# A four-layer graph network on one core: two gather passes fetch each edge tile once into a ring of 64 places, and the third pass alternates two score banks

## The chip, the cores and the metric

The kernel runs on one core of a Trainium2 chip. The metric is the device time in microseconds, the median of the runs. The profile is of one execution, taken by the hardware profiler. TensorE has two clock levels, 1.2 and 2.4 GHz; the profile shows the granted clock as a share of the upper one.

## What is computed

The inputs are 12500 nodes with 128 features and 200000 edges (src, dst), sorted by dst. Four graph layers follow each other with residuals and norms between them. What matters here is how a layer reads edges. Layer 0 is two passes of this form (each has its own weights):

```python
xl = x @ Wl + bl
xr = x @ Wr + br
xj = xl[src]
e = leaky_relu(xj + xr[dst], 0.2)
logits = e @ att
m = segment_max(logits, dst)
ex = exp(logits - m[dst])
denom = segment_sum(ex, dst)
out = segment_sum(ex[:, None] / (denom[dst] + 1e-16) * xj, dst) + bias
```

Layer 1 is done by source (a pass that scatters), layer 2 gathers a row and its score (the third gather pass), and layer 3 is a gather pass with eight heads.

## The kernel before, in words

**Tiles and steps.** Edges are laid out in tiles of 128 (one edge per partition), nodes in 98 blocks of 128. A step is a pair of one edge tile and one block of destination nodes that it touches; since the edges are sorted, a tile that crosses the border of a block is two steps or more. There are S = 1664 steps, NG = 104 groups of G = 16, and a group is four chunks (CH) of four steps. All data of a group sits in one of U = 4 slots: the rows gathered (`rows`), indices and offsets (`edge_sb`), one-hot rows (`oh_rows`), step rows (`step_sb`) and the offsets of the steps' node blocks (`row_sb`). The tables that fill these slots are made once, in the preparation (`dve_prep`, `dve_prep_rows`, `sp_prep`, `pe_prep`), and saved to DRAM.

**Stages in order.** Preparation with the first dense stage, gather pass E0 (table gather_a), a dense stage, pass E1 (gather_b), a dense stage, the source pass S1 (`*_sources`), a dense stage, gather pass E2 (the third, gather_s, `vector` is False: the score is one number per node), a dense stage, pass E3 (gather_c, eight heads), a dense stage. During E1, SyncE also issues 64 zeroing transfers for the scatter tables (L670).

**A gather pass, by engine.** Every engine has its own program, written out by hand, that runs a `turn` per group; a turn handles the group now, the group one before and the group two before. The loops unroll U = 4 turns.

- SyncE (`sp_edges`, L656): when the sums of the group four before are added (L661), it loads the four tables of a group (L663, L664, L665, L667).
- GpSimd (`pool_edges`, L674): for each step one indirect DMA gathers 128 rows into the slot (L685). It holds for the tables, for the block sums of the slot's last use (L682), and for the scores of the step LEAD = 10 before (L684). A tile that is two steps is gathered twice.
- TensorE (`pe_edges`, L690): at the start of a turn it loads 16 block offsets from `row_sb` into registers (`offsets`, L650). For each chunk of the group now (`side`, L706) it waits for the chunk's four gathers and multiplies, per step, the transposed one-hot with the node block at a register address (L718) and the identity with the gathered rows (L719). In the third pass it makes one column of scores per step instead (L721) into bank 2. Then come the distances for the next one-hots (L703), the sums of the group two before (`block_sums`, L723: L734 multiplies a weighted one-hot with the gathered rows), one small transpose of the softmax chain (L770 to L788), and the distances by edge (L743).
- ScalarE (`act_edges`, L799): L857 multiplies the scores by the slope, L807 makes one-hots by node, L843 takes the exponential, L821 makes weighted one-hots by edge.
- VectorE (`dve_edges`, L870): L890, L897 and L903 end the scores, L933 adds the block sums into `agg` at a register address, and the scans and small operations between them are the running maximum. In the third pass L1077 adds the scores of bank 2 to the gathered score, and TensorE's first chunk of the next group waits for it (L712).

**What sets the order.** A `wait_ge` against a constant or a loop value is a wait of the engine's sequencer or of the instruction itself; `hold_ge` is a wait that is followed by an increment of an anchor semaphore. Within an engine all is in order of the program. The lines that decide when a chunk of scores starts:

```python
w.wait_ge(L.onehot_t.at(it, c))
if L.vector:
    w.wait_ge(L.gat[c].at(it))
    w.wait_ge(L.larger.at(it, c - 2) if c >= 2 else L.larger.at(it, c + 2, lag=1))
elif c == 0:
    w.wait_ge(L.score.at(it, lag=1))
```

In the table of rows, an engine's name with a q (PEldq, SPq) is its sequencer, and a sequencer instruction is not counted as busy time. FUSED_REGOPS and ALU_OP are register arithmetic, TENSOR_LOAD loads registers from SBUF, EVENT_SEMAPHORE waits or increments. An fp32 matmul of 128 columns stands as two MATMUL and two LDWEIGHTS instructions.

## Time and profile before

| | |
|---|---|
| median of 3 runs | 14942.71 us (14898.92 to 14956.18) |
| profiled execution, first to last instruction (span) | 12937.2 us |
| profiled execution, its own time by the runs' clock | not recorded |
| PE busy / mean granted clock | 10759.5 us (83%) / 0.774 |
| DVE, ACT, POOL busy | 7923.7, 5625.6, 9422.6 us |
| L685 gathers, four passes | 4 x 1664, 943 to 947 ns at least and in the median |
| DMA, mean | 58 GB/s |

A reader of this profile has to keep in mind that the span is 2005.5 us shorter than the median of the runs, and that shares over the whole span mix eleven stages with different limits. The slices of the page show it: the granted clock is 0.9 in the first, second and last gather pass, about 0.65 in the source pass and 0.5 in the third gather pass.

### The profile page before, as it was taken

Reading aid. Unit: us, or ns where it says so; the run is one execution under the profiler, and the core shown is the slowest. Engines: PE = TensorE matmul, PEld = TensorE weight load, DVE = VectorE, ACT = ScalarE, POOL = GpSimd, SP = SyncE. Lnnn points to the kernel's source line nnn. Section 1 sums busy time; section 2 is a strip of 40 time slices with the busy share of each in tenths; the row PEclk is TensorE's granted clock in tenths of the full one; section 3 lists DMA queues with packets and bytes.
Section 4 is the critical chain, followed back from the end, with each engine's and each line's share of the span. In section 5 each row is a group of like instructions: output and inputs, shape, how many; then the busy total and the mean of one; then the engine's idle time right before and its main releaser. Section 6 shows DMA issues by size and latency. Waiting matters only on the chain.

```text
span 12937.2 us, 281212 instructions
## 1 busy us (share of the span) xinstructions
PE 10759.5 (83%) x62317; PEld 8677.3 (67%) x62317; DVE 7923.7 (61%) x29130; ACT 5625.6 (43%) x14105; POOL 9422.6 (73%) x8593
## 2 busy tenths in 40 slices
PE   5888887788888888888888886999999878888886
PEld 4666666666666666666666665777777656666664
DVE  7666666666666665555555555333333468888887
ACT  1555555455555553333333335344444553333334
POOL 3777777577777758888888885777777447777775
PEclk7999999899999966666666667555555689999997
DMA  3222222422222224444444445222222222222222
GB/s 96 55 55 55 55 55 55 131 66 55 55 55 55 55 43 39 39 39 39 39 39 39 39 40 130 57 56 55 55 55 55 55 67 62 62 63 62 62 63 61
DMA packets 808952, 748.00 MB, mean 58 GB/s; under 512 B 264685, under 2 KB 691174, under 8 KB 808254
## 3 DMA queue, kind: packets, MB, share of 16 engines
q0 software_dynamic: 453440, 550.05, 23.8%
q1 hardware_dynamic: 354814, 191.38, 5.6%
q14 instruction: 594, 4.87, 0.1%
q8 instruction: 104, 1.70, 0.1%
HBM read 548.62 MB, written 192.13 MB: 57 GB/s over the span
## 4 chain that ended last, share of the span: by engine, by line
PE 48%; issue 11%; DMA 10%; DVE 7%; POOL 3%; ACT 2%; DVEq 1%; POOLq 0%; SPq 0%; ACTq 0%
PE bank L734 12%; DMA scatter_s<-dst_side 7%; PE bank L718 6%; PE bank L721 6%; PE bank L719 5%; PE bank L1194 4%; PE bank L1200 3%; PE bank L1209 2%; DMA rows<-gather_c,edge_sb 2%; PE bank L703 2%; PE bank L743 2%; POOL rows L685 2%; POOL scatter_s L1161 1%; DVE dst_side L1287 1%; PE bank L1203 1%
## 5 line engine op out<-in xcount | busy, mean ns | idle before, releaser
L1161 POOL DMA_INDIRECT scatter_s<-dst_side x1664 | 2568.7, 1544 | 554.2 <-issue 283.5
L821 ACT ACTIVATE oh_e<-bank,weight,minus_w 128x128 f32<-128x128 f32 x4992 | 1879.1, 456 | 1439.0 <-PE bank L743 1372.4
L933 DVE SCALAR_TENSOR_TENSOR agg<-agg,rescale,bank 128x130 f32 x4992 | 1681.8, 337 | 1302.3 <-PE bank L734 1074.6
L719 PE MATMUL bank<-rows,ident 128*128 128x128 f32 x9984 | 2138.3, 300 | 0.0
L685 POOL DMA_INDIRECT rows<-gather_b,edge_sb x1664 | 1623.5, 976 | 608.9 <-issue 327.6
L685 POOL DMA_INDIRECT rows<-gather_c,edge_sb x1664 | 1678.9, 1009 | 529.1 <-issue 337.5
L685 POOL DMA_INDIRECT rows<-gather_a,edge_sb x1664 | 1622.9, 975 | 555.3 <-issue 321.7
L685 POOL DMA_INDIRECT rows<-gather_s,edge_sb x1664 | 1574.0, 946 | 571.9 <-issue 378.8
L734 PE MATMUL bank<-rows,oh_e 128*128 128x130 f32 x9984 | 1869.5, 343 | 34.3 <-DVE agg L933 17.8
L734 PEld LDWEIGHTS bank<-rows,oh_e 128*128 128x128 f32 x9984 | 1603.1, 242 | 244.3 <-issue 210.0
L857 ACT ACTIVATE lrelu<-bank 128x512 f32<-128x512 f32 x1248 | 745.6, 597 | 2336.9 <-PE bank L719 2302.7
L719 PEld LDWEIGHTS bank<-rows,ident 128*128 128x128 f32 x9984 | 1720.5, 216 | 0.0
L718 PE MATMUL bank<-dst_side,hT 128*128 x4992 | 1111.4, 307 | 615.9 <-issue 460.2
L718 PE MATMUL bank<-dst_side,oh_t 128*128 x4992 | 1152.1, 317 | 473.9 <-issue 297.6
L718 PEld LDWEIGHTS bank<-dst_side,hT 128*128 128x128 f32 x4992 | 829.8, 209 | 715.8 <-issue 703.8
L718 PEld LDWEIGHTS bank<-dst_side,oh_t 128*128 128x128 f32 x4992 | 868.0, 218 | 573.6 <-issue 558.1
L1279 DVE SCALAR_TENSOR_TENSOR dst_side<-iota,edge_sb,bank 128x98 f32<-128x98 f32 x1664 | 432.2, 314 | 1139.0 <-PE bank L1200 1138.6
L1194 PE MATMUL bank<-rows,dst_side 128*128 128x130 f32 x3328 | 797.2, 409 | 294.8 <-DVE dst_side L1270 287.7
L890 DVE TENSOR_TENSOR lrelu<-lrelu,bank 128x512 f32<-128x512 f32 x1248 | 849.7, 681 | 311.4 <-ACT lrelu L857 285.7
L1194 PEld LDWEIGHTS bank<-rows,dst_side 128*128 128x128 f32 x3328 | 673.6, 288 | 537.8 <-DVE dst_side L1270 336.8
L703 PE MATMUL bank<-oh_rows,oh_w 5*128 5x512 bf16 x1664 | 761.1, 457 | 121.0 <-ACT oh_t L807 81.6
L897 DVE TENSOR_TENSOR lrelu<-lrelu,att 128x512 f32<-128x512 f32 x1248 | 838.6, 672 | 1.8
(345 smaller groups left out, 18972.2 us busy)
## 6 DMA issues: line engine op xcount, KB each, us to landing
rows<-gather_a,edge_sb POOLq DMA_INDIRECT x1664
rows<-gather_b,edge_sb POOLq DMA_INDIRECT x1664
scatter_s<-dst_side POOLq DMA_INDIRECT x1664, 3.3
rows<-gather_s,edge_sb POOLq DMA_INDIRECT x1664
rows<-gather_c,edge_sb POOLq DMA_INDIRECT x1664
rows<-scatter_s SPq DMA_DIRECT2D x56, 455.0 KB, 6.2
scatter_s<-zeros SPq DMA_DIRECT2D x64, 390.0 KB
edge_sb<-edge_tab SPq DMA_DIRECT2D x520, 40.0 KB
```

Source lines behind the costliest of these rows:

```text
L685: e.indirect_dma_start(rows[:, u, g, 0:L.width], None, L.src_rows, bass.IndirectOffsetOnAxis(ap=edge_sb[:, u, g:g + 1].bitcast(I32), axis= ...
L703: e.matmul(bank[0][:, :], oh_w[:, :], oh_rows[:, it.slot(lag), c * CH * P:(c + 1) * CH * P], start=True, stop=True).then_inc(L.dist.sem, 1)
L718: e.matmul(o, oh, dst_flat[:, bass.ds(at[g], P)], start=True, stop=False)
L719: e.matmul(o, ident[:, :], rows[:, it.slot(), g, 0:P], start=False, stop=True).then_inc(L.side.sem, 1)
L721: e.matmul(bank[2][:, g:g + 1], oh, dst_flat[:, bass.ds(at[g], 1)], start=True, stop=True).then_inc(L.side.sem, 1)
L734: ins = e.matmul(sum_bank(g)[:, (g % 2) * AW:(g % 2) * AW + L.aw], oh_e[:, g % 8, :], r, start=True, stop=True)
L821: e.activation(oh_e[:, g % 8, :], bank[7][:, (g % CH) * P:(g % CH + 1) * P], ACT.Relu, bias=weight[:, it.slot(2, 2), g:g + 1], scale=minus ...
L890: e.tensor_tensor(lrelu[:, c % 2, :], lrelu[:, c % 2, :], bank[2 + c % 2][:, :], ALU.max).then_inc(L.larger.sem, 1)
L897: e.tensor_tensor(x3, x3, view(att[:, :], [(0, CH), (1, P)]), ALU.mult).then_inc(L.scored.sem, 1)
L933: e.scalar_tensor_tensor(old, old, rescale[:, it.slot(2, 2), g:g + 1], sum_bank(g)[:, (g % 2) * AW:(g % 2) * AW + L.aw], ALU.mult, ALU.add ...
L1161: e.indirect_dma_start(scatter_s[k], bass.IndirectOffsetOnAxis(ap=S_.target[:, it.slot(1), g:g + 1], axis=0), S_.summed[:, g % 8, :], None ...
L1194: e.matmul(bank[6 + h % 2][:, (g % 2) * XW:(g % 2 + 1) * XW], S_.same[:, g % 8, :], rows[:, v, g, :], start=True, stop=True).then_inc(S_.b ...
```

## The change

The first two gather passes (E0, E1) no longer gather per step. The edge tiles are numbered, TT = 1568 of them are gathered once each, in order, into a ring of RING = 64 places in the same buffer. New tables tell the place of each step's tile: in `row_sb`, per half group, 8 node offsets, 8 ring places for the scores now, 8 ring places for the sums two groups back, and 2 counts of tiles that must have landed. TensorE loads these 26 words at the start of each half group and reads the gathered rows at register addresses, in the score matmul and in the sums. GpSimd runs over tiles (`pool_tiles`) and holds once per four tiles for a permission. SyncE (`sp_tiles`) gives the permissions, after block sums have freed the places by a count from a register, loads the indices of a group of tiles, and announces each landed tile, looking 9 tiles back; TensorE waits for that announced count against a register. The four table loads of a group are issued by ScalarE, at the start of its turn, for the group after. In E1 the zeroing transfers go out one per tile. The preparation makes and saves the new tables. The other gather passes load their block offsets in two halves, and the third pass writes its scores into banks 2 and 3 in turn and waits for the scores of two groups before, not one.

```diff
+RING = U * G
+QUAD = 4
+SIGNAL_LAG = 9
...
+def tile_turns(eng, n, depth, turn):
+    peel = RING + n % RING
+    for t in range(peel):
+        turn(Turn(t, None, RING))
+    with eng.Fori(0, (n - peel) // RING) as j:
+        for t in range(RING):
+            turn(Turn(peel + t, j, RING))
+    for t in range(n, n + depth):
+        turn(Turn(t, None, RING))
...
+    NGT = -(-(S - NB + 1) // G)
+    TT = NGT * G
+    NGX = NGT + 2
+    TW = G + QUAD
...
+        def half_at(e, it, h):
+            lo = G + h * HROW
+            if not it.runs(0, NG):
+                return None, None, places(e, mybir.EngineType.PE, it, 2, lo + HG, lo + 2 * HG, (RING - 1) * XW), None
+            v = places(e, mybir.EngineType.PE, it, 0, lo, lo + HROW, (NB - 1) * P)
+            slots = [x.with_bounds(min_val=0, max_val=(RING - 1) * XW) for x in v[HG:3 * HG]]
+            return v[0:HG], slots[0:HG], slots[HG:], [nc.s_assert_within(x, 1, TT) for x in v[3 * HG:]]
...
+        def sp_tiles(e, L):
+            w = On(e, anchor)
+            needs = {}
+            def index(it):
+                u, i = it.slot(), it.number()
+                e.dma_start(tile_idx[:, u, :], tile_tab[bass.ds(i, 1), :, :].rearrange("o p k -> (o p) k")).then_inc(L.index_in.sem(it), 16)
+            def turn(it):
+                if it.runs(SIGNAL_LAG, TT):
+                    w.wait_ge(L.rows_in.at(it, lag=SIGNAL_LAG))
+                    e.sem_inc(L.landed.sem, 1)
+                if not it.runs(0, TT):
+                    return
+                full = it.n >= RING
+                if it.n % G == 0:
+                    w.hold_ge(L.index_in.at(tile_group(it)))
+                    index(tile_group(it, 2))
+                    if full:
+                        _, v = nc.values_load_multi_w_load_instructions(
+                            tile_idx[0:1, tile_group(it).slot(), G:TW], engines=[mybir.EngineType.SP], min_val=0, max_val=S // CH)
+                        needs["now"] = v
+                if it.n % QUAD == 0:
+                    if full:
+                        w.hold_ge((L.block.sem, needs["now"][it.n % G // QUAD] + L.block.base))
+                    e.sem_inc(L.go.sem, 1)
+                if it.j is None:
+                    for table, z0, z1 in L.zeroing[it.n:it.n + 1]:
+                        e.dma_start(...).then_inc(L.zeroed, 16)
+            for i in range(U):
+                step_tables(e, L, Turn(i))
+            index(Turn(0))
+            index(Turn(1))
+            tile_turns(e, TT, SIGNAL_LAG, turn)
...
+        def pool_tiles(e, L):
+            w = On(e, anchor)
+            w.wait_ge(L.opened.at(0))
+            def turn(it):
+                if it.n % QUAD == 0:
+                    w.hold_ge(L.go.at(tile_quad(it)))
+                slot = it.slot(0, RING)
+                e.indirect_dma_start(pool_rows[:, slot * XW:slot * XW + L.width], None, L.src_rows,
+                                     bass.IndirectOffsetOnAxis(ap=tile_idx[:, slot // G, slot % G:slot % G + 1], axis=0)
+                                     ).then_inc(L.rows_in.sem(it), 16)
+            tile_turns(e, TT, 0, turn)
...
-            def side(it, c, at):
+            def side(it, c, at, where, need):
                 w.wait_ge(L.onehot_t.at(it, c))
+                if L.by_tile:
+                    w.hold_ge((L.landed.sem, need[c % 2]))
+                elif L.vector:
+                    w.wait_ge(L.gat[c].at(it))
                 if L.vector:
-                    w.wait_ge(L.gat[c].at(it))
                     w.wait_ge(L.larger.at(it, c - 2) if c >= 2 else L.larger.at(it, c + 2, lag=1))
                 elif c == 0:
-                    w.wait_ge(L.score.at(it, lag=1))
+                    w.wait_ge(L.score.at(it, lag=2))
...
-                        e.matmul(o, oh, dst_flat[:, bass.ds(at[g], P)], start=True, stop=False)
-                        e.matmul(o, ident[:, :], rows[:, it.slot(), g, 0:P], start=False, stop=True).then_inc(L.side.sem, 1)
+                        e.matmul(o, oh, dst_flat[:, bass.ds(at[f], P)], start=True, stop=False)
+                        r = pool_rows[:, bass.ds(where[f], P)] if L.by_tile else rows[:, it.slot(), g, 0:P]
+                        e.matmul(o, ident[:, :], r, start=False, stop=True).then_inc(L.side.sem, 1)
                     else:
-                        e.matmul(bank[2][:, g:g + 1], oh, dst_flat[:, bass.ds(at[g], 1)], start=True, stop=True).then_inc(L.side.sem, 1)
+                        e.matmul(bank[2 + it.slot(0, 2)][:, g:g + 1], oh, dst_flat[:, bass.ds(at[f], 1)], start=True, stop=True).then_inc(L.side.sem, 1)
...
+                if L.by_tile and it.runs(-1, NG) and (it.j is not None or it.n + 1 >= U):
+                    ahead = Turn(it.n + 1, it.j)
+                    w.hold_ge(L.edist.at(it, NCH - 1, lag=U - 1))
+                    w.hold_ge(L.acc.at(it, 0, lag=U - 1))
+                    w.hold_ge(L.tab.at(ahead, lag=U))
+                    step_tables(e, L, ahead)
```

The last part stands in ScalarE's turn; `block_sums` reads its rows at `pool_rows[:, bass.ds(where[g % HG], XW)]` in the same way. In the preparation the diff adds a load of the sources, their conversion to float (1664 columns), 13 transposes into banks 4 to 7, four copies out of them, some ten small operations for the new words of the tables, and one more table that is saved.

## Rows read from the trace of the kernel before

**Rows 1.** Windows view, one stretch of the first and one of the third gather pass.
```profile
core 0: us, PE busy (x) PEld busy (x) DVE busy (x) ACT busy (x) POOL busy (x), PEclk, DMA share, GB/s
300.00:2340.00 2040.00, 1650.05 (x12038) 1373.55 (x12036) 1374.64 (x4175) 1080.35 (x2684) 1554.58 (x1593) 0.94 0.21 55
...
8120.00:10160.00 2040.00, 1934.61 (x8835) 1594.10 (x8835) 786.49 (x3174) 838.71 (x2278) 1513.37 (x1600) 0.50 0.25 56
```

**Rows 2.** Source view of L685: count, ns min/median/max, first and last start in us.
```profile
L685 POOL DMA_INDIRECT rows<-gather_a,edge_sb x1664: 943/947/1764, 217.9 to 2346.9; - x185
L685 POOL DMA_INDIRECT rows<-gather_b,edge_sb x1664: 941/947/1762, 2449.6 to 4579.3; - x185
```

**Rows 3.** Timeline of GpSimd in the preparation: start us, length us, instruction, idle before.
```profile
51.07 0.95 POOL L403 DMA_INDIRECT dst_side<-in_dst_dram,tcoli  x1 [0.30 <-issue]
52.32 0.95 POOL L403 DMA_INDIRECT dst_side<-in_dst_dram,tcoli  x1 [0.31 <-issue]
```

**Rows 4.** Timeline of TensorE and GpSimd around one chunk of the second pass.
```profile
3017.29 0.95 POOL L685 DMA_INDIRECT rows<-gather_b,edge_sb  x1 [0.30 <-PE bank L719]
...
3018.46 0.38 PE L743 MATMUL bank<-oh_w,oh_rows 5*128 5x128 bf16 x4
...
3020.03 0.48 PE L718 MATMUL bank<-dst_side,hT 128*128 x2 [1.19 <-issue]
```

**Rows 5.** Groups by line, 300 to 2340 us: busy us, mean ns, idle before.
```profile
L718 PE MATMUL bank<-dst_side,oh_t 128*128 x1593 | 363.3, 314 | 168.1 <-issue 139.5 <-DMA rows<-gather_a,edge_sb 15.0 <-DVE lrelu L890 12.8
L718 PE MATMUL bank<-dst_side,hT 128*128 x1590 | 351.2, 305 | 210.4 <-issue 210.2
```

**Rows 6.** Source views of TensorE's sequencer: loads (whole run), others in one group.
```profile
L651 PEldq TENSOR_LOAD <-row_sb x520: 1101/1105/3375, 218.6 to 12704.5; - x174
...
L718 PEldq FUSED_REGOPS  x4: 37/37/37, 3009.5 to 3009.9; - x4
...
L718 PEldq FUSED_REGOPS  x16: 37/37/37, 3009.5 to 3025.2; - x16
...
L138 PEldq ALU_OP  x20: 32/32/32, 3010.0 to 3026.0; - x20
L138 PEldq EVENT_SEMAPHORE  x12: 51/51/3190, 3010.2 to 3029.8; - x12
...
L145 PEldq EVENT_SEMAPHORE  x7: 51/51/51, 3011.4 to 3026.9; - x7
```

**Rows 7.** Timeline of SyncE's queue and GpSimd at the starts of passes one and two.
```profile
214.49 0.35 SPq L663 DMA_DIRECT2D edge_sb<-edge_tab  x1
...
217.88 0.95 POOL L685 DMA_INDIRECT rows<-gather_a,edge_sb  x1 [48.21 <-DMA step_sb<-step_tab]
...
220.13 0.32 SPq L667 DMA_DIRECT2D step_sb<-step_tab  x1
...
2447.48 7.28 SPq L670 DMA_DIRECT2D scatter_s<-zeros  x9
```

**Rows 8.** Source views of three lines of the preparation.
```profile
L475 DVE SCALAR_TENSOR_TENSOR dst_side<-dst_side,rows,ones x13: 1950/1951/1953, 14.4 to 38.3; 128x1663 f32<-128x1663 f32 x13
...
L587 DVE CAST agg<-bank x13: 291/292/293, 52.5 to 189.4; 128x128 int32<-128x128 f32 x13
...
L442 PE MATMUL bank<-ident,rows x13: 299/308/448, 51.5 to 188.9; 128*128 128x128 f32 x13
```

**Rows 9.** Timeline of TensorE over one group of the third pass.
```profile
9005.62 0.60 PE L703 MATMUL bank<-oh_rows,oh_w 5*128 5x512 bf16 x1 [0.77 <-ACT oh_t L807]
9006.46 1.86 PE L721 MATMUL bank<-dst_side,oh_t 128*128 x8 [0.23 <-DVE logit L1077]
...
9026.89 1.86 PE L721 MATMUL bank<-dst_side,oh_t 128*128 x8 [0.17 <-DVE logit L1077]
```

184 lines of the change are left out of this document (126 added, 58 removed).

## The prediction

> **What bounds the kernel now.** I first read the windows view for two long stretches, one in the first gather pass and one in the third [rows 1]. In the first pass TensorE's array is busy 1650.05 of 2040 us at a granted clock of 0.94, VectorE 1374.64, GpSimd 1554.58. No engine looks full. Then the rows of the gathers [rows 2]: the 1664 gathers of the first pass start between 217.9 and 2346.9 us, so one every (2346.9 - 217.9) / 1663 = 1.280 us, and the second pass has the same pace. Two gathers of the preparation, issued back to back with no wait between them, stand 1.25 us apart, 0.95 busy and 0.30 that is nobody's wait [rows 3]. So GpSimd in the passes runs at what a gather costs, and "busy 76%" hides an engine that has no free time. Third, who waits for it: in the chain of one chunk (four steps) the last gather that it needs ends at 3018.24, the array has finished everything before at 3018.84, and the chunk's first matmul starts at 3020.03, 1.79 us after the gather's end and after 1.19 us of idle array [rows 4]. Grouped, the array is idle 168.1 + 210.4 = 378.5 us before L718 in 2040 us [rows 5]; a group of 16 steps takes 16 x 1.280 = 20.48 us, so 99.6 groups, 3.80 us each. The bound of passes one and two is the number of gathers times 1.28 us. The third pass differs: the granted clock is 0.50, the lower level of 1.2 GHz, and the array is busy 1934.61 of 2040 us [rows 1]; TensorE bounds it, with GpSimd just behind.
>
> **Gathers removed.** The table has 1664 steps, a tile that crosses a block border is a step twice, and each step gathers. The change gathers tiles: ceil((1664 - 98 + 1) / 16) x 16 = 1568. At 1.280 us [rows 2] 96 fewer gathers are 122.9 us per pass, 245.8 us for two. The holds before each gather become one in four; I give this nothing, because the gathers without any hold have the same 0.30 us gap [rows 3]. The excess over 1.25 us (47 us per pass) I let shrink with the count only.
>
> **Does TensorE follow?** GpSimd's new pace is 1568 x 1.280 / 104 = 19.30 us per group, so of the array's 3.80 us there remain 2.62. Against that stand new instructions of its sequencer. In one group it now runs 16 address computations for L718, 20 + 12 register and wait instructions of L138, 7 holds of L145 and one register load [rows 6]. Address computations follow each other by some 0.12 us although they show 37 ns (four within 3009.5 to 3009.9). Added are 32 address computations (L719's and L734's tiles), four waits against a register of about two instructions each, and a second load. That is (56 + 40) x 0.125 = 12.0 us plus loads. A load of 16 words took 1.105 us; two of 26 words are no row, so between 2 x 1.1 = 2.2 (price by instruction) and 52 x 0.069 = 3.6 us (price by word); I take 2.9, halfway, since no row has another size. Sum 14.9 us, at most 15.6, under 19.3. This work runs ahead of the array, and L718 has had a register address all along at the array's full pace. What can be exposed is the load in the middle of a group, after the last matmul of a chunk, and the extra waits: above, 1.8 + 4 x 0.25 = 2.8 us against 2.62 of room; below, nothing, and not less, since nothing is taken from that place. I take half. So cost nothing, covered by the wait for the gather; without that cover 1.4 us per group.
> The new wait on TensorE is for a landing that SyncE announces. Behind it stand the chunk's score matmuls and then the sums by L734, for which VectorE's L933 waits; the hop adds some tenths to the 1.79 us and shifts the pass by that once. On SyncE the announcements, the permissions for GpSimd, the index loads and, in pass two, the zeroing transfers stand in one line behind each landing. SyncE looks 9 tiles back, 11.5 us, against 1.79 us of landing, so its permission to gather should be there in time; the ring lets GpSimd run some 30 tiles ahead of the scores where it had 10.
> The Trainium skill, page "Runtime: NRT & Kernel Launch" (section Instruction fetch mechanics) states about 200 ns per register for such a load, even in bulk. The trace does not agree: by that rule 16 registers would be 3.2 us where this trace has 1.105, and 52 would be 10.4 us (an estimate by that page of the Trainium skill); it is a rival below.
>
> **Moved and added.** The four table loads go from SyncE's queue to ScalarE's, 1.5 us of issue per group at the start of its turn (16 issues with their address work take 6.0 us) [rows 7]. ScalarE is busy 1080.35 of 2040 us [rows 1], and behind the loads and their three holds (for things a turn old or more) stand the exponential and the first one-hot activations, which L734 needs only after a chunk of scores. They are issued one turn ahead instead of four groups ahead, some 10 us before TensorE reads them: nothing. If that cover failed, TensorE would wait for the tables' landing, at most 3.4 us per group (first issue to first gather at the pass's start) [rows 7]. At the start of a pass 16 table loads now go ahead of the first index load: 12/16 x 6.0 us + 0.8 for the index and the permission = 5.3 us later; 6 in the second pass, where issues are slower; 12 together, between 0 and 20. The 64 zeroing transfers of pass two cost SyncE 7.28 / 9 = 0.81 us each [rows 7]; one per tile leaves 0.47 us for the rest of a tile's work: between 0 and 30 us, I take 5.
> Preparation: a conversion of 1664 columns (1.95 us by L475), four copies of up to 512 columns (4 x 4 x 0.29 = 4.7 at most), a dozen small operations at about 0.2 us, 13 transposes that TensorE waits out [rows 8]. VectorE sets the end there: 5 to 15 us, I take 8.
>
> **Third pass.** A group takes 9026.89 - 9006.46 = 20.43 us. Before its first score chunk the array waits 0.23 and 0.17 us for the scores of the group before (L1077), which the second bank takes away [rows 9]; the 0.77 us before the second L703 waits for ScalarE and stays. 104 x 0.20 = 21 us. The register load is split in two, +1.1 us of a sequencer that is ahead of an array at half clock: nothing. Bounds: nothing (the wait reappears at ScalarE), and 104 x (20.43 - 16 x 1.25) = 45 us, where GpSimd's gathers end it. I take 21, the wait's own row.
>
> **Sum.** -245.8 - 21 + 12 + 5 + 8 = -241.8 us, on a profiled span of 12937.2 us. No time of that execution other than its span is shown; the runs' median is 14942.7, 2005.5 us above. I take that part as unchanged: 14942.7 - 242 = 14701, rounded 14700 (-1.6%). If the rows were stretched in the runs like the total (1.155), it would be 14663.
>
> **Rivals.**
> (a) TensorE follows, but not fully: the exposed 2.8 us and a hold from VectorE's additions make 19.9 us per group. For it: the room is 2.62 us and my upper bound larger. Saved 0.58 x 208 = 121 us; total 14943 - 121 - 21 + 25 = 14826.
> (b) Slower: TensorE's sequencer becomes the bound. Place: between the last matmul of a chunk and the next L718. Price, if all is exposed: 32 x 0.125 + 4 x 0.25 + the second load 1.1 = 6.1 us on the array's own 20.48 - 3.80 = 16.68, so 22.8 us. It decides from 3.80 us exposed. +2.3 x 208 = +478, total about 15420; half way past the point, 15200. Against it: 15.6 us of sequencer work fit into 19.3.
> (c) A load costs by the word and far more than its row says. It decides when the two loads take 20.48 - 12.0 = 8.5 us, as the sequencer then needs the group's whole time. At 10 us, nine times the row, 22.0 us per group, +1.5 x 208 = +316, total 15260. Against: 1.105 us for 16 words [rows 6].
> By the rule of the Trainium skill's page named above, 10.4 us would make it 22.4 us per group and some 15340 in all, an estimate by that page; the trace does not agree, with a third of what the rule gives for 16 words.
> (d) The change doesn't do what it says: SyncE's in-order landings, index loads and a register load once per 16 tiles hold GpSimd back by the 0.08 us per gather that would undo it (1.36 against 1.28). Nothing in the rows prices a load on SyncE. Total 14943 - 21 + 25 = 14947.
>
> **How the numbers follow.** Forecast 0.66, (a) 0.12, (b) 0.09, (c) 0.02, (d) 0.11. A measurement of this kernel can tell about 0.5% (75 us) from no change; forecast and (a) lie beyond it: faster 0.78, same 0.11, slower 0.11. The range: downward the stretched sum with the third pass's 45 us, 14943 - (246 + 45 - 15) x 1.155 = 14624; upward past (a) to 14890, which leaves out (b), (c), (d) and little of the rest, 0.22.
>
> **What would show it.** Right: 1568 gathers per pass of gather_a and gather_b at 1.28 us, first to last 2006 us instead of 2129; idle array before L718 near 2.6 us per group; third-pass group at 20.2 us. Wrong: gathers with gaps over 0.30 us released by SyncE (d) or by TensorE's block sums (a, b); loads of TensorE over 1.8 us (c); L718 chunks starting well over 2 us after the gather.

## The result and the profile after

The kernel after took 15855.93 us (median of 4 runs, 15833.76 to 15881.46) against 14935.04 us (14898.92 to 14956.18), a ratio of 1.0621 with the interval 1.0602 to 1.064: slower, by over 900 us, where some 240 us less were forecast. In a later series both were measured again beside each other: 15847.98 against 15086.65 us, ratio 1.0501 (1.048 to 1.0523). Ratios leave out two single executions that lie far above all others of their kernel, 25460.62 us in two_banks and 18983.86 us in half_gathers, for which no trace was taken.

The page of the profiled execution after, its span and first rows:

```profile
span 15848.5 us, 291298 instructions
...
PE 11653.7 (74%) x62330; PEld 9413.2 (59%) x62330; DVE 7929.2 (50%) x29144; ACT 5582.6 (35%) x14105; POOL 9220.0 (58%) x8401
```

Span and time of this execution (15850.32 us) are 2 us apart. For the kernel before, 2005.5 us lay between the profiled execution and the median of the runs. The windows view of after, for stretches of the first and of the third pass with gathers, answers to [rows 1]:

```profile
core 0: us, PE busy (x) PEld busy (x) DVE busy (x) ACT busy (x) POOL busy (x), PEclk, DMA share, GB/s
300.00:2900.00 2600.00, 1747.30 (x10638) 1458.98 (x10639) 1218.39 (x3689) 946.90 (x2371) 1296.61 (x1322) 0.76 0.15 36
10240.00:12280.00 2040.00, 1580.20 (x7124) 1291.19 (x7125) 635.38 (x2564) 677.47 (x1844) 1207.59 (x1280) 0.50 0.21 44
```

No engine is busy beyond 78% of either stretch, where in [rows 1] GpSimd with its gaps, and in the third pass TensorE at 95%, filled the time. The source views of the gathers (L813 in the ring passes, L829 in the other two) answer to [rows 2]:

```profile
L813 POOL DMA_INDIRECT rows<-gather_a,tile_idx x1568: 938/944/1718, 237.3 to 3274.2; - x196
L813 POOL DMA_INDIRECT rows<-gather_b,tile_idx x1568: 938/944/1642, 3420.1 to 6423.8; - x196
...
  SPq L791: 2300.7, 529
```
```profile
L829 POOL DMA_INDIRECT rows<-gather_s,edge_sb x1664: 938/944/1067, 9963.9 to 12607.8; - x185
```

The 96 gathers per pass are gone as foreseen (1568), and one still takes 0.944 us. But the pass lasts 3036.9 us from first to last gather, not 2006: a group of 16 steps takes 3036.9 / 104 = 29.2 us, and GpSimd stands idle for SyncE's permission ("SPq L791", 2300.7 us in the two passes). TensorE hardly waits for SyncE's announcements (L777); the waits view from 300 to 2900 us has one such wait (us in total, times, longest):

```profile
PE bank L866 <- SPq L777: 1.0, 1, 1.0
```

The third pass, hardly changed, went from 20.4 to 2643.9 / 104 = 25.4 us per group. Two things needed an explanation: the passes that the change touches, and the one that it hardly touches.

The first view that explains something is the source view of TensorE's register loads (L725), first over much of the first pass, then over one group of it, then over one group of the third pass. Its columns are ns minimum, median, maximum, then first and last start in us:

```profile
L725 PEldq TENSOR_LOAD <-row_sb x198: 2100/3483/6167, 325.2 to 3196.9; - x198
...
L725 PEldq TENSOR_LOAD <-row_sb x2: 2105/4124/6144, 1011.0 to 1026.4; - x2
...
L725 PEldq TENSOR_LOAD <-row_sb x2: 592/1270/1947, 11011.3 to 11012.0; - x2
```

A group has two loads of 26 words, and they are not alike: 6.14 us for one, 2.11 us for the other. In the third pass the two loads of 8 words take 0.59 and 1.95 us. In [rows 6] one load of 16 words took 1.105 us. The slow one always fetches the second half of the table row, which begins at byte 168; the first half begins at byte 64. What it does to TensorE stands in the timeline of the same group (start, length, instruction, idle time before and its releaser):

```profile
1009.86 2.10 PE L886 MATMUL bank<-rows,oh_e 128*128 x8 [5.64 <-ACT oh_e L977]
...
1018.01 0.79 PE L866 MATMUL bank<-dst_side,hT 128*128 x2 [5.52 <-issue]
```

The load of 1011.0 to 1017.1 us keeps the next target-side matmul from being issued: 5.52 us of idle time, "issue". In [rows 4] that place cost 1.19 us.

### The profile page after: what moved, and what is told of

Read it like the earlier page. It is cut to its first block, busy times and chain, and to the rows that moved or that the text cites. A ratio compares the mean times of both kernels' runs of the same rounds, so it can differ in the third digit from the quotient of the medians.

```text
span 15848.5 us, 291298 instructions
## 1 busy us (share of the span) xinstructions
PE 11653.7 (74%) x62330; PEld 9413.2 (59%) x62330; DVE 7929.2 (50%) x29144; ACT 5582.6 (35%) x14105; POOL 9220.0 (58%) x8401
## 4 chain that ended last, share of the span: by engine, by line
PE 31%; another core or an unknown queue 14%; issue 12%; DVE 8%; DMA 5%; ACT 5%; POOL 1%; DVEq 1%; SPq 0%; ACTq 0%; POOLq 0%
PE bank L886 7%; DMA scatter_s<-dst_side 5%; PE bank L866 4%; PE bank L868 3%; PE bank L1356 3%; PE bank L1362 2%; ACT oh_e L977 2%; PE bank L1371 2%; PE bank L870 2%; PE bank L847 1%; PE bank L895 1%; DVE agg L1104 1%; POOL scatter_s L1323 1%; DVE lrelu L1052 1%
## 5 line engine op out<-in xcount | busy, mean ns | idle before, releaser
L886 PE MATMUL bank<-rows,oh_e 128*128 (+1 forms) x9984 | 2047.9, 364 | 738.5 <-ACT oh_e L977 463.8
L813 POOL DMA_INDIRECT rows<-gather_b,tile_idx x1568 | 1536.2, 980 | 1613.3 <-SPq L791 1180.1
L868 PE MATMUL bank<-rows,ident 128*128 (+1 forms) x9984 | 2436.8, 334 | 11.9 <-issue 11.5
L813 POOL DMA_INDIRECT rows<-gather_a,tile_idx x1568 | 1536.1, 980 | 1555.6 <-SPq L791 1120.6
L829 POOL DMA_INDIRECT rows<-gather_c,edge_sb x1664 | 1655.1, 995 | 1058.6 <-issue 426.2
L829 POOL DMA_INDIRECT rows<-gather_s,edge_sb x1664 | 1570.7, 944 | 1099.8 <-issue 430.0
L866 PE MATMUL bank<-dst_side,hT 128*128 x4992 | 1275.4, 345 | 1133.1 <-issue 985.8
L868 PEld LDWEIGHTS bank<-rows,ident 128*128 128x128 f32 x9984 | 2017.0, 250 | 16.9 <-issue 16.7
L866 PEld LDWEIGHTS bank<-dst_side,hT 128*128 128x128 f32 x4992 | 974.5, 243 | 1218.5 <-issue 1177.8
L866 PE MATMUL bank<-dst_side,oh_t 128*128 x4992 | 1320.3, 356 | 469.7 <-issue 369.2
L866 PEld LDWEIGHTS bank<-dst_side,oh_t 128*128 128x128 f32 x4992 | 1016.1, 252 | 573.3 <-issue 554.3
L886 PE MATMUL bank<-xw,oh_e 128*128 128x136 f32 x3328 | 602.4, 332 | 442.5 <-DVE xw L1075 218.7
```

Source lines behind the costliest of these rows:

```text
L813: e.indirect_dma_start(pool_rows[:, slot * XW:slot * XW + L.width], None, L.src_rows, bass.IndirectOffsetOnAxis(ap=tile_idx[:, slot // G, ...
L829: e.indirect_dma_start(rows[:, u, g, 0:L.width], None, L.src_rows, bass.IndirectOffsetOnAxis(ap=edge_sb[:, u, g:g + 1].bitcast(I32), axis= ...
L866: e.matmul(o, oh, dst_flat[:, bass.ds(at[f], P)], start=True, stop=False)
L868: e.matmul(o, ident[:, :], r, start=False, stop=True).then_inc(L.side.sem, 1)
L886: ins = e.matmul(sum_bank(g)[:, (g % 2) * AW:(g % 2) * AW + L.aw], oh_e[:, g % 8, :], r, start=True, stop=True)
```

## The experiments

**First series: is the profile of before typical, and what do single parts of the change do?** The kernel before once more:

> The kernel before, unchanged, to see where the 2005.5 us between its profiled execution (span 12937.2 us) and its other runs (median 14935 us) lie; in the kernel after, span and time are 2 us apart. Theory 1 (the profiled execution of before was a rare quick one, and its usual runs pay something in each group of the gather passes): span near 14930 us, the extra time in the four passes with gathers or in all stages, and it shows as idle stretches of TensorE, VectorE and ScalarE together. Theory 2 (the difference lies outside the span, in the start or the end): span near 12937 us again while the time is near 14930 us.

It took 15080.49 us (before beside it 15083.55), and its profiled execution has a span of 15071.7 us. So the 2000 us lie inside the span, and the execution on which the whole prediction rests was an unusual one. The source view of its gathers, answering to [rows 2]:

```profile
L685 POOL DMA_INDIRECT rows<-gather_a,edge_sb x1664: 938/944/1764, 221.6 to 2846.4; - x185
L685 POOL DMA_INDIRECT rows<-gather_b,edge_sb x1664: 938/944/1764, 2947.8 to 5572.2; - x185
L685 POOL DMA_INDIRECT rows<-gather_s,edge_sb x1664: 938/944/1067, 9073.8 to 11767.6; - x185
L685 POOL DMA_INDIRECT rows<-gather_c,edge_sb x1664: 938/944/1865, 12098.9 to 14848.6; - x185
```

A group of the first two passes takes 2624.8 / 104 = 25.24 us where [rows 2] gave 20.5, one of the third 25.9, though each gather still takes 0.944 us. So the third pass of after, at 25.4, has lost nothing by the change, and of the 8.7 us per group between 20.5 and 29.2 in the first, 4.7 belong to the usual runs of before and 4.0 to the change. The pass with scatters is as long as ever (L1161, trace of before, then before_again):

```profile
L1161 POOL DMA_INDIRECT scatter_s<-dst_side x1664: 1536/1543/1657, 4746.9 to 7825.7; - x185
```
```profile
L1161 POOL DMA_INDIRECT scatter_s<-dst_side x1664: 1536/1542/1657, 5738.8 to 8812.7; - x185
```

The waits view of before_again from 300 to 2340 us (engine, line, releaser: us in total, times, longest) shows what is new there:

```profile
ACT lrelu L857 <- PE bank L719: 480.0, 137, 8.8
...
ACT oh_e L821 <- remote: 279.9, 81, 8.6
...
ACT lrelu L857 <- remote: 197.8, 59, 8.9
DVE agg L933 <- remote: 181.3, 34, 10.0
```

"remote" marks a wait whose end the view can put down to no instruction. The trace of before has none in this stretch. What happens in one is seen in the timeline of before_again in its third pass:

```profile
9505.80 0.28 PE L785 MATMUL bank<-ident,run_max 16*128 16x16 f32 x1
...
9506.31 0.63 PE L703 MATMUL bank<-oh_rows,oh_w 5*128 5x512 bf16 x1
...
9509.18 0.17 DVE L1050 TENSOR_TENSOR shifted<-masked,bank 128x16 f32<-128x16 f32 x1 [5.26 <-remote]
...
9510.02 0.60 ACT L807 ACTIVATE oh_t<-bank 128x512 f32<-128x512 f32 x1 [5.85 <-remote]
```

TensorE's L785, for which VectorE's L1050 waits, is recorded as done at 9506.08 us, but VectorE starts 3.1 us later. ScalarE's L807 starts 3.1 us after the end of L703 (9506.94), whose result it reads. The semaphore records say the same: in the third pass TensorE's updates stop for 3.5 us and more over and over (over 170 times from 9100 to 11700 us, 4.9 us in the mean; once from 8100 to 10200 us in the trace of before), then come in a burst, with a median of 0.5 us after the last update of a gather. In some 86% of these gaps an instruction that raises a semaphore of TensorE is recorded as ended over 1 us before the updates resume. Some update records are missing from the trace (about 600 of 3280 of TensorE's in this stretch and one in eight in the first pass, where the trace of before lacks 1 to 3%), so single gaps may be such a hole; the idle time of the engines that wait is not. GpSimd, ScalarE and VectorE all wait for TensorE's news in the meantime.

In the third pass the granted clock is no cause: it is 0.50 (1.2 GHz) in both traces, with and without these stalls. In the first pass it takes part. From 300 to 2340 us it is 0.81 in before_again and 0.94 in before, and TensorE is busy 19.9 us per group (1609.06 us in 80.8 groups) where it was 16.6 (1650.05 in 99.6). No run separates how far the lower clock there follows from the stalls or adds to them.

The kernel after with its halves aligned:

```
-    HROW = 3 * HG + NCH // 2
+    HUSED = 3 * HG + NCH // 2
+    HROW = -(-HUSED // 4) * 4
...
-            v = places(e, mybir.EngineType.PE, it, 0, lo, lo + HROW, (NB - 1) * P)
+            v = places(e, mybir.EngineType.PE, it, 0, lo, lo + HUSED, (NB - 1) * P)
```

> The kernel after with two words of padding behind each half of a group's table row, so that the second half begins 176 bytes into the row and not 168. In the trace of after TensorE's load of 26 words alternates between 2.10 us (first half, at byte 64 of the row) and 6.15 us (second half, at byte 168), and in the later passes the two loads of 8 words take 0.59 and 1.94 us. Theory A (where the words begin decides: from a multiple of 16 bytes four words come per 0.27 us, otherwise one word per 0.24 us): all loads of 26 words take 2.1 us, all of 8 words 0.59 us; some 4.05 us per group go in the first two passes and 1.35 us in the other two, at most 98 x 2 x 4.05 + 104 x 2 x 1.35 = 1075 us in all, so 14780 to 15300 us. Theory B (the second load of a group is slow because something else is under way there, such as the other engines' work or the checks of the values): the second load still takes 6.15 us and the time stays near 15856 us.

15327.17 us, ratio 1.0156 (1.0134 to 1.0179) to before. Its loads from 300 to 2900 us:

```profile
L727 PEldq TENSOR_LOAD <-row_sb x200: 679/2103/2117, 328.0 to 2894.7; - x100
```

What theory A says of the loads holds; its range of times, up to 15300 us, is missed by 27 us. Against the kernel after run again in a later series (after_again, below) it is 521 us quicker.

Two banks alone, and the load moved by 8 bytes alone, each on the kernel before:

```
-                    w.wait_ge(L.score.at(it, lag=1))
+                    w.wait_ge(L.score.at(it, lag=2))
...
-                        e.matmul(bank[2][:, g:g + 1], oh, ...
+                        e.matmul(bank[2 + it.slot(0, 2)][:, g:g + 1], oh, ...
```

> The kernel before with nothing changed but the two banks for the scores of the third pass (and the last one, which shares the code). The prediction's step: 0.2 us of wait per group gone, some 21 us in the third pass and as much in the last: 14890 to 14935 us. Rival (the two banks are part of the loss, the third pass being 525 us longer in the trace of after than in that of before): over 15200 us.

> The kernel before with the block offsets that TensorE loads for a group moved 8 bytes further in the table row (byte 72 instead of 64), two words of padding before and two behind; nothing else. Theory A (where the words begin decides): TensorE's load of 16 words takes 16 x 0.24 = 3.9 us instead of 1.105 us; the passes gain up to 2.8 us per group, 104 x 4 x 2.8 = 1165 us at most, and at least 200 us in the third pass, where TensorE has no room. Theory B (the place in the row is no matter): 1.1 us per load and no change of the time.

two_banks: 15073.1 us, ratio 0.999 (0.998 to 1.0001), nothing that can be measured; its third pass is 2686.0 us from first to last gather, 7.8 us less than in before_again, not 21. It adds nothing to the loss either. (The last pass, which the expectation counts in, does not take the changed branch: like the first two it multiplies rows, and the branch with one column of scores belongs to the third pass alone.) shifted: 15136.27 us, ratio 1.0038 (1.0026 to 1.005), with its loads at 3.8 us (the maximum and a few short ones are those of other passes and of waits):

```profile
L653 PEldq TENSOR_LOAD <-row_sb x520: 1101/3801/10412, 222.1 to 14887.6; - x174
```

So moving words by 8 bytes makes 16 of them take 3.8 us in place of 1.1, but 2.7 us more per group at a group's start cost 52.7 us in all, 0.13 us per group, not the 200 us at least that were expected.

**Second series: what sets a group, and what the rest of the change costs.** Gathers of 2 rows in place of 128, in both schemes:

```
+                        n = P if it.j is None else 2
-                        e.indirect_dma_start(rows[:, u, g, 0:L.width], None, L.src_rows,
+                        e.indirect_dma_start(rows[0:n, u, g, 0:L.width], None, L.src_rows,
```

> The kernel before, where from the fourth group or so of each of its four passes with gathers each gather brings 2 rows in place of 128 (the other 126 rows of its tile are left out: what an earlier gather left there is used). The number of gathers, of their semaphore updates and all other work stay. before_again: 25.25 us per group in the first two passes, 25.9 in the third, of which GpSimd's 16 gathers take 20 us (1.25 each). Theory 1 (in the usual runs TensorE and the engines that wait for it set the time of a group, and its late semaphore updates come without the gathers' doing): still 24 to 26 us per group, time within 3% of 15080. Theory 2 (it is the gathers' traffic or descriptors that hold TensorE's updates back): passes fall to some 20 us per group or under, the time to 13000 or less.

> The same with the kernel aligned: every gather outside the unrolled starts of the four passes brings 2 rows of 128 (the rest left out). It shows what a group of the new scheme costs TensorE and the rest without GpSimd's gathers, against small_gathers for the old scheme. If TensorE's added sequencer work is on the path (32 addresses of 0.115 us and two loads of 2.1 us in place of one of 1.1 us, some 6.8 us of sequencer time per group, partly hidden): 1 us or more per group above small_gathers in the first two passes, the other passes equal. If it is all hidden: equal in all.

small_gathers took 15159.84 us, ratio 1.0048 (1.0032 to 1.0064), although the first pass moves 6 GB/s where before_again moves 45. The windows view of each, small_gathers first:

```profile
300.00:2800.00 2500.00, 1952.22 (x11853) 1606.14 (x11852) 1361.25 (x4110) 1031.69 (x2643) 1418.00 (x1567) 0.80 0.03 6
```
```profile
300.00:2800.00 2500.00, 1976.41 (x11929) 1615.86 (x11929) 1368.45 (x4145) 1044.81 (x2667) 1579.39 (x1580) 0.80 0.18 45
```

So the bytes of the gathers do not set the time. This fits theory 1 as far as the time goes; whether the late updates come without the gathers' doing it does not settle, for the number of gathers is the same. aligned_small: 15466.86 us (2 runs, 1.0252), 307 us over small_gathers. Of these, 222 us lie in the two ring passes (2769.5 and 2747.0 us against 2646.0 and 2648.2), 1.07 us per group, as expected if the added sequencer work is on the path. This pair shows that the ring scheme has a cost of its own whatever the gathers bring, but not on which engine.

Fixed addresses in place of registers (aligned, rows not read from the ring), and the table loads on ScalarE (on the kernel before):

```
-                        r = pool_rows[:, bass.ds(where[f], P)] if L.by_tile else rows[:, it.slot(), g, 0:P]
+                        r = dst_flat[:, f * P:f * P + P] if L.by_tile else rows[:, it.slot(), g, 0:P]
...
-                    r = pool_rows[:, bass.ds(where[g % HG], XW)] if L.by_tile else rows[:, it.slot(2), g, 0:XW]
+                    r = dst_flat[:, g % HG * P:g % HG * P + XW] if L.by_tile else rows[:, it.slot(2), g, 0:XW]
```

> The kernel aligned, but the 32 matmuls of a group of the first two passes that read a gathered tile read columns at fixed addresses instead of the ring (so the gathered rows are left out of the result; the gathers, the register loads and all waits stay). It prices addresses in registers. aligned: 15327 us. Theory A (they are exposed): 32 x 0.115 = 3.7 us of TensorE's sequencer per group go, 1 to 3.7 us of it visible, so 200 to 750 us less. Theory B (hidden beside the matmuls): under 50 us.

> The kernel before, with the loads of each group's four tables in the first two passes issued by ScalarE with three waits, as in the kernel after, in place of SyncE; nothing else. The prediction's step: nothing, at most 3.4 us per group. If ScalarE's issuing or its waits are on the path, up to 104 x 2 x 3.4 = 707 us more; if not, within 0.2% of before.

fixed_places: 15285.11 us, 42 us under aligned: 32 addresses in registers per group are nearly covered (0.2 us per group), as the prediction took them to be. tables_act: 15097.68 us, ratio 1.0006 (0.9996 to 1.0016): nothing, as predicted.

**Third series: TensorE's matmuls, updates and loads.** The matmuls that add the gathered rows, left out in the first two passes (`L.wide` is the last one):

```
-                        e.matmul(o, oh, dst_flat[:, bass.ds(at[g], P)], start=True, stop=False)
-                        e.matmul(o, ident[:, :], rows[:, it.slot(), g, 0:P], start=False, stop=True).then_inc(L.side.sem, 1)
+                        if L.wide:
+                            ...
+                        else:
+                            e.matmul(o, oh, dst_flat[:, bass.ds(at[g], P)], start=True, stop=True).then_inc(L.side.sem, 1)
```

> The kernel before without the 16 matmuls of each group in the first two passes that add the gathered rows to the target sides (so the gathered rows are left out of the scores there); gathers, waits and the rest stay. It asks what sets a group of these passes in the usual runs (25.25 us). Theory 1 (TensorE's own matmuls and the late arrival of its semaphore updates): 16 x 0.213 = 3.4 us per group less or more than that, 350 us per pass, some 14380 us in all or less. Theory 2 (GpSimd's gathers with their waits, as the prediction had it): nothing changes. Theory 3 (the chain between VectorE and ScalarE): less than 100 us in all.

15056.65 us, ratio 0.9981 (0.9969 to 0.9993): 30 us less, where theory 1 had some 700. The run is a weaker test than it looks, as its windows view shows beside that of before_again above:

```profile
300.00:2800.00 2500.00, 1883.27 (x8853) 1455.90 (x8851) 1371.42 (x4170) 1060.53 (x2681) 1575.03 (x1591) 0.61 0.18 45
```

A quarter of the matmuls is gone (8853 against 11929), but the granted clock of the stretch fell from 0.80 to 0.61, and TensorE was busy 1883.27 us where it had been busy 1976.41. That is 1.1 us per group given back, not 3.4. The better evidence against TensorE's matmuls as the bound of a group is half_gathers, below: it does all of them in 17.1 us per group.

fewer_updates puts `ins.then_inc(L.side.sem, CH)` behind a chunk in place of an update per tile:

> The kernel before, in which TensorE's target-side matmuls of all four passes raise their semaphore once per chunk by 4 in place of four times by 1; nothing else. In the usual traces TensorE's semaphore updates arrive up to 5.7 us late, once or more per group, while its instructions are recorded on time. Theory 1 (the number of TensorE's updates holds them back: 12 of some 35 per group go): fewer and shorter stalls, over 200 us less. Theory 2 (something else holds them): within 0.5% of before, or slightly slower because GpSimd's waits end later.

15154.05 us, ratio 1.0044 (1.0027 to 1.0061): slightly slower, theory 2.

few_words loads `lo .. lo + HG` and the two counts only, on fixed_places:

> fixed_places with 8 and 2 words loaded per half of a group in place of 26 (the places of the rows are not used there, so the result does not change against fixed_places): 2 x 2.1 us of loads per group become 2 x (0.59 + some 0.3 to 0.5) us. Theory A (the loads are what TensorE still pays over the kernel before, 0.7 us per group in aligned): 0.5 to 2 us per group less, 100 to 400 us below the 15285 us of fixed_places. Theory B (they are hidden, and the rest is the waits on GpSimd's tiles and the ends of the passes): within 50 us.

15190.13 us, 95 us under fixed_places, with four loads per group of 0.54 to 0.61 us. Just under theory A's 100 us and beyond theory B's 50: the loads of a group are 1.9 us shorter, and a quarter of that, 95 / 208 = 0.46 us, shows in the time.

> The kernel after, unchanged, on this chip, for traces of the same chip: ratio to before 1.0602 to 1.064 as first measured, so near 16020 us; against aligned some 700 us more, of it 98 x 4.05 us per pass at most in each of the first two passes and under 1.35 us per group in the other two. If aligned gained from the padding of the tables rather than from the loads, the difference would also lie in other stages.

15847.98 us, ratio 1.0501, lower than the first 1.0621, so the 16020 us were missed. Its gathers and, below, those of aligned:

```profile
L813 POOL DMA_INDIRECT rows<-gather_a,tile_idx x1568: 938/944/1555, 235.7 to 3215.3; - x196
L813 POOL DMA_INDIRECT rows<-gather_b,tile_idx x1568: 938/944/1607, 3357.3 to 6315.7; - x196
```
```profile
L815 POOL DMA_INDIRECT rows<-gather_a,tile_idx x1568: 942/947/1711, 237.8 to 2937.6; - x196
L815 POOL DMA_INDIRECT rows<-gather_b,tile_idx x1568: 942/947/1760, 3073.5 to 5782.9; - x196
```

The first pass is 2979.6 against 2699.8 us, the second 2958.4 against 2709.4: 529 us, all of what the alignment brings (the medians differ by 521). The 1.35 us per group of the later passes do not show. The befores beside the two runs are only 3 us apart (15086.65 and 15083.55 us).

**Fourth series: the number of gathers, the place of a load, GpSimd's waits.** Every second gather left out, the same load also ahead of the third chunk, and one wait per four gathers:

```
+                        if g % 2 and (it.j is not None or it.n >= PEEL):
+                            continue
```
```
+                    if now and c == 2:
+                        at = at[0:G // 2] + offsets(e, mybir.EngineType.PE, it, 0, G + OFF, P)[G // 2:]
```
```
-                        w.hold_ge(L.side.at(it, g - LEAD) if g >= LEAD else L.side.at(it, g + G - LEAD, lag=1))
+                        last = g + CH - 1
+                        if g % CH == 0:
+                            w.hold_ge(L.side.at(it, last - LEAD) if last >= LEAD else L.side.at(it, last + G - LEAD, lag=1))
```

> The kernel before, where outside the first 8 groups of each of its four passes with gathers only every second tile is gathered (the other tiles of a chunk keep what the first groups left there); waits, matmuls and the rest stay. It halves GpSimd's gathers, their 16 semaphore updates each and their bytes: 10 us of GpSimd per group in place of 20. Theory 1 (a group takes 25.2 us for reasons that have nothing to do with GpSimd): time within 1% of 15085. Theory 2 (the number of gathers, not their size, holds TensorE's updates back): passes of 20 us per group or less and over 1000 us less in all.

> The kernel shifted (TensorE loads a group's 16 words from byte 72 in 3.8 us at the start of a group, which cost only 0.38% over the kernel before), with the same load made a second time ahead of the third chunk, as the kernel after has its second load. Theory A (a load in the middle of a group is exposed, one at the start is not, for there TensorE's sequencer is ahead): 2 to 3.8 us more per group in the four passes, 800 to 1600 us over shifted (15136). Theory B (only the sum per group counts, and 7.6 us of loads are still mostly covered): under 200 us more.

> The kernel before, with GpSimd's wait for TensorE's progress made once per four tiles in place of at each tile (12 of its 21 waits per group go in all four passes); nothing else. GpSimd stands idle some 5 us of a group in the usual traces. Theory 1 (GpSimd is not what sets a group): within 0.5% of before. Theory 2 (its waits are the handshake that a group is bound by): over 200 us less.

half_gathers took 12247.21 us, ratio 0.8094 (0.8077 to 0.811). Its gathers, the windows view of its first and third pass, and, of the waits with an unknown end in the first pass, the one with the largest total (30.7 us in 11 waits):

```profile
L706 POOL DMA_INDIRECT rows<-gather_a,edge_sb x896: 942/947/1667, 220.4 to 2001.2; - x180
```
```profile
300.00:1900.00 1600.00, 1491.38 (x11398) 1237.72 (x11398) 1297.65 (x3961) 1011.48 (x2549) 849.56 (x792) 0.98 0.15 37
7600.00:9400.00 1800.00, 1708.52 (x7807) 1407.99 (x7806) 694.72 (x2806) 743.07 (x2016) 663.27 (x702) 0.50 0.14 30
```
```profile
ACT lrelu L878 <- remote: 30.7, 11, 3.7
```

A group takes 1780.8 / 104 = 17.1 us, TensorE is 93% busy and at its higher clock nearly throughout, and the late updates are all but gone. The third pass is back at 2159.7 / 104 = 20.8 us per group with TensorE 95% busy, as in the first trace of before (20.4 us, 95%). With small_gathers this says: what holds TensorE's updates back is tied to the number of gathers, not to what they carry. Whether it is their issue by GpSimd or the 16 semaphore updates with which each one lands is not separated; both were halved.

mid_load took 15512.73 us, ratio 1.0258 (1.0241 to 1.0275), 376 us over shifted by the medians. The two series have different times of before (15083.55 and 15115.11 us); by the ratios it is 0.022 x 15100 = 332 us, 0.8 us per group in four passes, less than theory A's 2 to 3.8 and more than theory B's 200 us in all. The load in the middle takes 3.8 us of the sequencer and costs 0.8, where 2.7 us more at the start cost 0.13: some four to five times as much per us of load. This is no pure test of the place, for the second load also doubles the sum per group, and no run has both loads at the start.

fewer_holds: 15405.13 us, ratio 1.0191 (1.0174 to 1.0208), slower, which neither theory had. Its edit does two things: there are fewer waits, and the first gather of four now waits for the tile 7 before it, as the fourth did for the tile 10 before. lead7, below, has the shorter lead alone and costs nothing. Why it is slower stays open; 188 of the 290 us lie in the third pass (2882.1 us against 2693.8).

**Last: the spacing of the gathers.** `LEAD = 5`, `LEAD = 7`, and a memset of 128x8 behind each gather:

> The kernel before with LEAD = 5 in place of 10: GpSimd may issue the gather of a tile once TensorE has done the target side of the tile 5 before it, not 10. In the usual traces TensorE's semaphore updates stop for 3.5 us and more while GpSimd issues gathers one behind the other, and come in a burst some 0.5 to 0.7 us after the last gather's own updates; half_gathers (every second gather left out) had hardly any of that and took 12247 us. Theory 1 (back-to-back gathers hold TensorE's updates back until GpSimd, out of its lead, pauses): with half the lead each stall is shorter and the passes come nearer to GpSimd's 20.4 us per group: 13500 to 14900 us. Theory 2 (only the number of gathers counts, not how they are spaced): within 1% of before. Theory 3 (a shorter lead only makes GpSimd wait more): 15300 us or more.

> The same with LEAD = 7: under theory 1 between before and lead5, under theory 2 the time of before within 1%, under theory 3 between before and lead5 on the slower side.

> The kernel before with a tiny memset of 128x8 on GpSimd behind each gather of the four passes (and a wait for the one before it), so that its gathers cannot follow one another at 1.25 us; nothing else. All 16 gathers per group stay. Theory 1 (gathers back to back hold TensorE's semaphore updates back; a gap behind each lets them through): gathers 1.4 to 1.7 us apart with few stalls, 22.4 to 24.5 us per group in place of 25.2, 14200 to 14900 us. Theory 2 (each gather costs its share however it is spaced, as lead7 suggests, whose time did not change): the added GpSimd time is hidden or added, within 1% of before or slower.

lead7 is the same as before (15101.96 us, 1.0005, 0.9996 to 1.0015), lead5 slower (15970.55 us, 1.0589, 1.057 to 1.0607), within theory 3. But lead5's trace shows part of theory 1 as well. From 300 to 2800 us of the first pass, gaps of 3.5 us and more in which an instruction of TensorE that raises a semaphore had ended over 1 us before the updates resumed are 63, against 179 in before_again; in the third pass they are as many as before (152 against 148). What the first pass gains there is more than lost in the handshake: GpSimd waits 2980.4 us for TensorE's L719 over the run, against 1130.1. So a shorter lead did not help the time, and it is not shown that the spacing of gathers has no part in the stalls.

paced took 15248.91 us (1.0121, 1.0102 to 1.0141), but it did not do what it was made for: the memset fitted into the 0.30 us between two gathers, and they still follow each other at 1.26 us. Whether the number or the spacing of gathers holds the updates back stays open.

## Why the prediction was wrong, step by step

**The ground of the sum.** The prediction summed against one execution of 12937.2 us and took the 2005.5 us up to the median "as unchanged". This is the step that failed first: the 1.280 us per gather, taken as what bounds the two passes, was read from an execution unlike the usual ones. These 2000 us lie in the passes with gathers, some 4.7 us per group in the first two (25.24 against 20.5) and 5.5 in the third (25.9 against 20.4), which with the fourth are nearly all of the 15071.7 - 12937.2 = 2134.5 us between the two spans. In the usual runs a group is not 16 gathers at 1.280 us; GpSimd, at 16 x 1.25 = 20 us, waits for TensorE's late updates. So the 96 gathers less per pass, worth 245.8 us in the prediction, bring no gain that shows: few_words, the ring scheme with its loads made short and its addresses fixed, is still at 1.0069 (1.0051 to 1.0086) of before. That they are worth nothing is not shown. half_gathers gained 2868 us for 4 x 768 gathers, 0.93 us each in the mean; at that rate, an estimate from this one run, 192 gathers would bring 180 us, and other costs of the ring scheme would hide them. No run has the scheme without the saving. That a rare execution was the one profiled was bad luck; but a difference of 2000 us between profile and runs was seen and stepped over.

**TensorE's room.** Room of 2.62 us per group was set against up to 2.8 us exposed. In the usual runs there is no such room at every place. The failed terms are the price of the loads and the part of them that is exposed, which was put at nothing: 1.1 to 1.8 us taken for a load of 26 words, 2.10 and 6.15 us measured. By difference between kernels (medians of the series, in which before stands at 15083.55 to 15086.65 us): the unaligned half 521 us; the words beyond 10 per half 95; the addresses in registers 42; what is left over before, 103 us in few_words. Of these, 16 us stand ahead of the first gather (238.1 against 221.6 us, where 8 + 5 were predicted), 27 and 28 us in the two passes, and 30 us between them (131.8 us from the last gather of the first to the first of the second, against 101.4; some 6 were predicted). Together 761 us, the whole of 15847.98 - 15086.65.

**Rivals.** (b) had the right place, TensorE's sequencer between the last matmul of a chunk and the next target side, and the right sign, at 15420 us; with 0.09 it was held far too unlikely, and most of the loss at this place is a load whose price it had not known. That the sequencer bounds the whole group is not shown: with short loads and fixed addresses the group still takes 25.5 us. (c), a load that costs more than its row, was what happened to one half; with 2.10 + 6.15 = 8.25 us for both it came close to its own condition of 8.5. Neither's time was near: they had 15420 and 15260 us. The trace of before has 1.1 us for 16 words and that of after 2.1 for 26 where they begin well, 0.07 to 0.08 us per word, and 6.15 / 26 = 0.24 us per word where they do not. The Trainium skill (page "Runtime: NRT & Kernel Launch", section "Instruction fetch mechanics") has about 200 ns per register even in bulk. The unaligned loads come near that, the aligned ones cost 0.35 to 0.4 of it. The page gives its figure for uncached loads over AXI, and no run here shows that these loads from a row on the chip go that way, so the nearness of the unaligned ones may be chance. (d), SyncE's handshake, shows in after as GpSimd's idle time, but TensorE waits for a landing once, 1.0 us, in 2600 us (L777, above). (a) did not come about.

**What held.** Register addresses came at nearly no cost (42 us in all) and table loads on ScalarE at none (1.0006); the number of gathers and the length of one were as forecast. The third pass gained 7.8 us, not 21, within the noise.

**What stays open.** Why gathers delay TensorE's semaphore updates, why the one profiled execution of before was free of it, and from which number or spacing on it sets in. No version among these that does all of the work beats the kernel before; half_gathers shows that some 2800 us would be there for one with half the gathers.

## What to carry to other kernels

Compare the span of the profiled execution with the time of the usual runs before anything is summed; where they differ by more than a few us, take another profile, since the bound may be a different one. Let blocks of words that an engine loads into registers begin at a multiple of 16 bytes, and try long loads at the start of a group, where they cost less here than in its middle. To know whether an engine bounds a stage, take much of its work away in a run: here the size of the gathers, a quarter of TensorE's matmuls in two passes and a third of its updates moved the time by under half a per cent each, and the number of gathers by 19%. Then look whether the work is really gone: with a quarter of the matmuls left out, the granted clock fell from 0.80 to 0.61 and the engine was busy nearly as long.

## What the runs showed of the hardware

- A register load by TensorE from the table row on the chip takes 1.10 us for 16 words, 0.59 for 8 and 2.10 for 26 where they begin at byte 64 or 176 of the row, and 3.80, 1.95 and 6.15 us from byte 72 or 168. few_words also has loads of 2 words from byte 160 and 272; with those of 8 words they take 0.54 to 0.61 us. All quick starts are multiples of 16, the slow ones are not; no others were tried.
- TensorE's semaphore updates can stop for 4.9 us in the mean, over a hundred times in a pass, though its instructions are recorded on time, and GpSimd starts some four gathers in such a gap. With half the gathers this all but ends (8 gaps from 300 to 1900 us, where before_again has 202 from 300 to 2800), and the pass with scatters 1.85 us apart kept its length.
- The size of a gather (2 or 128 rows) changes the time by under 0.5%, and GpSimd's own for one from 0.944 to 0.85 us.
- With 8853 matmul instructions of TensorE in 2500 us in place of 11929, its granted clock was 0.61 in place of 0.80, and it was busy 1883.27 us in place of 1976.41.
- A short GpSimd memset between two gathers costs 0.01 us of their spacing: it fits into the 0.30 us that are there anyway.
